# Channel stage: moments of two norms by five operations on eight columns of raw statistics, token record of 129 numbers

**Trace summary.** One profiled execution on the slowest core, in us unless ns is written; L12 is line 12 of the kernel. 1 busy time (PEld: TensorE's weight loads), 2 busy tenths in 40 slices (PEclk: granted clock), 3 DMA queues, 4 the chain that ended last, 5 costly groups with the idle time before them and its releaser, 6 DMA issues. The chain is left out here.

```text
span 5095.6 us, 77188 instructions
## 1 busy us (share of the span) xinstructions
PE 4345.3 (85%) x15937; PEld 2401.9 (47%) x15937; DVE 4018.8 (79%) x12720; ACT 1722.8 (34%) x3867; POOL 2082.0 (41%) x2516
## 2 busy tenths in 40 slices
PE   8999999999999999999997847777777777754777
PEld 4444444444444444444443315565565655622333
DVE  8998999999999999999987746778877787841444
ACT  2222222222222222222226735555555555620000
POOL 3333333333333333333320007777777777720000
PEclk9999999999999999999998978899998898967666
DMA  2333333333333333333349997777777786758999
GB/s 76 111 99 103 107 94 111 92 109 94 110 92 110 93 110 101 102 108 93 111 132 354 398 368 242 236 239 251 227 253 231 238 257 222 241 196 327 374 413 382
DMA packets 497497, 969.21 MB, mean 190 GB/s; under 512 B 111216, under 2 KB 117808, under 8 KB 484848
## 3 DMA queue, kind: packets, MB, share of 16 engines
q1 hardware_dynamic: 492528, 956.38, 56.3%
q0 software_dynamic: 4608, 9.58, 0.7%
HBM read 526.43 MB, written 439.35 MB: 190 GB/s over the span
## 5 line engine op out<-in xcount | busy, mean ns | idle before, releaser
L578 PE MATMUL psum<-basis,herm 128*128 128x512 f32 x4608 | 2148.2, 593 | 0.0
L578 PEld LDWEIGHTS psum<-basis,herm 128*128 128x128 f32 x4608 | 820.1, 191 | 738.4 <-issue 672.9
L734 DVE SCALAR_TENSOR_TENSOR basis<-z,basis 128x512 f32<-128x512 f32 x1792 | 1127.2, 675 | 0.0
L629 ACT ACTIVATE z<-psum 128x512 f32<-128x512 f32 x256 | 152.8, 597 | 1939.5 <-PE psum L564 1939.5
L657 POOL TENSOR_TENSOR rstd<-var_eps,minus_half 128x4 f32<-128x4 f32 x512 | 680.3, 1329 | 40.3
L655 POOL TENSOR_TENSOR var_eps<-moments,eps_t 128x4 f32<-128x4 f32 x256 | 140.9, 550 | 1340.9 <-DVE moments L712 952.0
L1082 PE MATMUL psum<-band,blur_in 128*128 128x320 f32 (+4 forms) x2944 | 655.5, 376 | 0.0
L1082 PEld LDWEIGHTS psum<-band,blur_in 128*128 128x128 f32 x2944 | 534.8, 206 | 111.1 <-issue 20.4
L1125 ACT ACTIVATE blur_in<-blur_in,shift_c,root 128x128 f32<-128x128 f32 x1024 | 421.3, 482 | 385.0 <-POOL shift_c L1194 384.8
L707 DVE BATCH_NORM_STATS2 sub_stats<-psum 128x6 f32<-128x128 f32 x2048 | 451.1, 281 | 3.3 <-PE psum L595 1.7
L1190 POOL TENSOR_TENSOR root<-var_sum,half 128x8 f32<-128x8 f32 (+1 forms) x263 | 424.4, 1614 | 1.7 <-POOL minus_c L1184 0.5
(11 more groups left out here) (140 smaller groups left out, 5281.5 us busy)
## 6 DMA issues: line engine op xcount, KB each, us to landing
chunk<-wx_dram SPq DMA_DIRECT2D x36, 2048.0 KB, 19.1
token_dram<-tokens SPq DMA_DIRECT2D x256, 260.0 KB, 5.0
x_in<-in_x_dram SPq DMA_DIRECT2D x256, 256.0 KB, 3.0
x_dram<-x SPq DMA_DIRECT2D x256, 256.0 KB, 2.0
rstd_rows<-rstd_dram SPq DMA_DIRECT2D x256, 256.0 KB, 3.4
wx_dram<-wx SPq DMA_DIRECT2D x32, 2048.0 KB, 6.6
y_dram<-chunk SPq DMA_DIRECT2D x32, 2048.0 KB, 18.6
x_ring<-x_dram SPq DMA_DIRECT2D x256, 256.0 KB, 4.2
```

The lines of the kernel that those rows point to most:

```text
L578: mm = pe.matmul(p_conv[c % 2][:], herm[:, k, :], basis[:, c % 2, k, :], start=(k == 0), stop=(k == DEG))
L734: dve.scalar_tensor_tensor(basis[:, k, d, :], z2[:, k, :], float(CENTRE[d]), basis[:, k, d - 2, :], ALU.subtract, ALU.mult).then_inc(basis ...
```

**Old kernel.**

| what | value |
|---|---|
| time, median of 3 (lowest to highest) | 5092.59 us (5091.95 to 5097.09) |
| profiled execution, its time and its span | 5097.26 us, 5095.6 us |
| busy over the span: PE, DVE, ACT, POOL | 4345.3, 4018.8, 1722.8, 2082.0 us |
| busy from 3500 to 4300 us of the span: PE, DVE, ACT, POOL | 611.25, 639.44, 453.49, 608.23 us |
| granted TensorE clock from 3500 to 4300 us | 0.89 of full speed |
| GpSimd waiting there for the moments of VectorE | 136.7 us |

**Reference program.**

```python
# x: 32 x 128 x 64 x 64; layer 0 leaves x (convolution part) and its token mixer's result
x = x + _L1_conv_ref(_ln_c(x), L1_conv_kernel)     # 4x4 blur of the channel norm, eps 1e-6
t = _to_tokens(x)                                  # tokens x 128 channels
t = t + _L1_ffn_ref(_ln_t(t), gate_w, gate_b, weight1, weight2)   # token norm, eps 1e-5
# in _L1_ffn_ref: logits = x @ gate_w.T + gate_b; softmax over the tokens of an image;
# the 8 best tokens of each of 64 experts are gathered and weighted; experts' outputs are added back
```

**Change tried.** Before, VectorE takes the four statistics of a turned tile (six numbers for each of four groups of 128) and combines them by four aggregates into mean and variance; it does so twice in a step, once for each norm. After, it takes the statistics of both tiles first, and then five operations on the 8 columns of both norms form, from the two halves' means and sums of squares, the difference of the halves' means, the sum of their squares, twice the mean (4 columns), the squared difference times 32, and the sum of squared distances. The factor 128 goes into the small constants, the band, the gates and the weights. GpSimd's negated mean comes ahead of its addition of eps, and waits for twice the mean alone. The record that is stored for a token drops its mean, and has 129 numbers in place of 130.

```diff
--- before.py
+++ after.py
@@ -286,18 +286,23 @@
         band = sb("band", [P, 6, IMG_W], scope=scope_c)
         x_ring = sb("x_ring", [P, PT, TOK], scope=scope_c)
         y_ring = sb("y_ring", [P, 4, T], scope=scope_c)
-        parts_c = sb("parts_c", [P, 2, SUB, 6], scope=scope_c)
+        parts = sb("parts", [P, 2, 2 * SUB, 6], scope=scope_c)
         both_eps = sb("both_eps", [P, 2 * SUB], scope=scope_c)
         eps_t8 = sb("eps_t8", [P, 8], scope=scope_c)
         half8 = sb("half8", [P, 8], scope=scope_c)
-        mom = sb("mom", [P, 2, 2 * SUB, 2], scope=scope_c)
+        apart = sb("apart", [P, 2 * SUB], scope=scope_c)
+        apart_sq = sb("apart_sq", [P, 2 * SUB], scope=scope_c)
+        within = sb("within", [P, 2 * SUB], scope=scope_c)
+        squares_c = sb("squares_c", [P, 2, 2 * SUB], scope=scope_c)
+        twice_mean = sb("twice_mean", [P, 2, SUB], scope=scope_c)
         var_sum = sb("var_sum", [P, 2, 2 * SUB], scope=scope_c)
         root = sb("root", [P, 4, 2 * SUB], scope=scope_c)
         minus_c = sb("minus_c", [P, 2, SUB], scope=scope_c)
         shift_c = sb("shift_c", [P, 4, SUB], scope=scope_c)
         blur_in = sb("blur_in", [P, 8, TOK], scope=scope_c)
-        parts_t = sb("parts_t", [P, 2, SUB, 6], scope=scope_c)
-        ROW = P + 2
+        minus_half_c = sb("minus_half_c", [P, SUB], scope=scope_c)
+        ROW = P + 1
+        ROOT_P = float(np.sqrt(P))
         tokens = sb("tokens", [P, 4, SUB, ROW], scope=scope_c)
         rows_c = sb("rows_c", [P, 2, TOK], scope=scope_c)
         logits = sb("logits", [P, 2, T], scope=scope_c)
@@ -332,6 +337,7 @@
         x2_turned = sem("x2_turned")
         parts_c_done = sem("parts_c_done")
         mom_c_ready = sem("mom_c_ready")
+        squares_ready = sem("squares_ready")
         var_ready = sem("var_ready")
         minus_ready = sem("minus_ready")
         root_ready = sem("root_ready")
@@ -343,7 +349,7 @@
         x3_stored = [sem(f"x3_stored{i}") for i in range(4)]
         x3_turned = sem("x3_turned")
         parts_t_done = sem("parts_t_done")
-        mom_t_ready = sem("mom_t_ready")
+        mom_step = sem("mom_step")
         tokens_ready = sem("tokens_ready")
         root_stored = sem("root_stored")
         rows_c_loaded = [sem(f"rows_c_loaded{i}") for i in range(2)]
@@ -1139,8 +1145,8 @@
                     act.activation(blur_in[:, n % 8, :], p_x2[n % 2], ACT.Copy).then_inc(x2_copied, 1)
                 if has(-2):
                     n = c - 2
-                    wait_c(act, mom_t_ready, r, n)
-                    act.activation(tokens[:, n % 4, :, P:P + 2], mom[:, n % 2, SUB:2 * SUB, :], ACT.Copy)\
+                    wait_c(act, squares_ready, r, n + 7)
+                    act.activation(tokens[:, n % 4, :, P], squares_c[:, n % 2, SUB:2 * SUB], ACT.Copy)\
                        .then_inc(tokens_ready, 1)
                 if pair is not None and m == EXP_AT:
                     exponentials(1)
@@ -1162,26 +1168,25 @@
                 pool.memset(m[:], 0.0).then_inc(diag_step, 1)
                 pool.wait_ge(diag_step, 2 * k + 1)
 
-                pool.affine_select(out=m[:], in_=m[:], compare_op=ALU.not_equal, fill=1.0, base=shift + 1,
+                pool.affine_select(out=m[:], in_=m[:], compare_op=ALU.not_equal, fill=ROOT_P, base=shift + 1,
                                    pattern=[[-1, 4], [1, IMG_W]], channel_multiplier=-1).then_inc(diag_step, 1)
 
-            for tile, part, value in ((both_eps, slice(0, SUB), 1e-6), (both_eps, slice(SUB, 2 * SUB), 1e-5),
-                                      (eps_t8, slice(0, 8), 1e-5), (half8, slice(0, 8), -0.5)):
+            for tile, part, value in ((both_eps, slice(0, SUB), P * 1e-6), (both_eps, slice(SUB, 2 * SUB), P * 1e-5),
+                                      (eps_t8, slice(0, 8), P * 1e-5), (half8, slice(0, 8), -0.5),
+                                      (minus_half_c, slice(0, SUB), -0.5)):
                 pool.memset(tile[:, part], value).then_inc(diag_step, 1)
-            pool.wait_ge(diag_step, 8)
+            pool.wait_ge(diag_step, 9)
 
             def step(r, c, has):
                 if has(-2) or has(5):
 
                     k = c % 2
                     lo, hi = (0 if has(5) else SUB), (2 * SUB if has(-2) else SUB)
-                    if has(-2):
-                        wait_c(pool, mom_t_ready, r, c - 2)
                     if has(5):
                         wait_c(pool, mom_c_ready, r, c + 5)
-                    pool.tensor_tensor(var_sum[:, k, lo:hi], mom[:, k, lo:hi, 1], both_eps[:, lo:hi], ALU.add).then_inc(var_ready, 1)
-                    if has(5):
-                        pool.tensor_tensor(minus_c[:, k, :], mom[:, k, 0:SUB, 0], minus_one[:], ALU.mult).then_inc(minus_ready, 1)
+                        pool.tensor_tensor(minus_c[:, k, :], twice_mean[:, k, :], minus_half_c[:], ALU.mult).then_inc(minus_ready, 1)
+                    wait_c(pool, squares_ready, r, c + 5)
+                    pool.tensor_tensor(var_sum[:, k, lo:hi], squares_c[:, k, lo:hi], both_eps[:, lo:hi], ALU.add).then_inc(var_ready, 1)
                     if has(1) and (not isinstance(r, int) or c >= -1):
                         alone(pool, blur_in_ready, 2 * PT * r + c + 2)
                     if not isinstance(r, int) or c >= 6:
@@ -1218,7 +1223,7 @@
                             in_offset=bass.IndirectOffsetOnAxis(ap=row[:, k:k + 1], axis=0)).then_inc(rows_landed, 16)
                 if pair is not None and m == CHOSEN_AT:
                     alone(pool, rows_landed, 8 * 16 * (pair + 1))
-                    pool.tensor_tensor(chosen_var[:], chosen_rows[:, :, P + 1], eps_t8[:], ALU.add).then_inc(chosen_step, 1)
+                    pool.tensor_tensor(chosen_var[:], chosen_rows[:, :, P], eps_t8[:], ALU.add).then_inc(chosen_step, 1)
                     pool.wait_ge(chosen_step, 2 * pair + 1)
                     pool.tensor_tensor(chosen_root[:], chosen_var[:], half8[:], ALU.pow).then_inc(chosen_step, 1)
 
@@ -1228,7 +1233,7 @@
             dve.wait_ge(gates_turned, 1)
             dve.tensor_copy(gates_t[:], banks[0][:, 0:E]).then_inc(gates_copied, 1)
             dve.wait_ge(gates_turned, 2)
-            dve.tensor_copy(gates_c[:], banks[1][:, 0:E]).then_inc(gates_copied, 1)
+            dve.tensor_scalar(gates_c[:], banks[1][:, 0:E], ROOT_P, None, ALU.mult).then_inc(gates_copied, 1)
             dve.wait_ge(diag_step, 4)
             dve.tensor_copy(diags[IMG_W:P, :, :], diags_low[IMG_W:P, :, :]).then_inc(gates_copied, 1)
             dve.wait_ge(c_loaded, 80)
@@ -1248,20 +1253,42 @@
                 dve.memset(image_base[half * E:(half + 1) * E, :], float(half * T)).then_inc(masked, 2)
             dve.wait_ge(masked, 4)
 
-            def token_moments(r, n, given, src, parts, parts_done, k, first, ready, used):
+            def token_parts(r, n, given, src, half, done):
+
                 wait_c(dve, given, r, n)
                 for j in range(SUB):
-                    ins = dve.bn_stats(parts[:, n % 2, j, :], src[:, j * P:(j + 1) * P])
-                ins.then_inc(parts_done, 1)
-                for s, ahead, per in used:
-                    wait_c(dve, s, r, n - 2 + ahead, per=per)
-                if not isinstance(r, int) or n >= 2:
+                    ins = dve.bn_stats(parts[:, n % 2 if half else (n + 1) % 2, half * SUB + j, :], src[:, j * P:(j + 1) * P])
+                ins.then_inc(done, 1)
+
+            def token_moments(r, c, has):
+
+                k = c % 2
+                lo, hi = (0 if has(5) else SUB), (2 * SUB if has(-2) else SUB)
+                at = slice(lo, hi)
+                if has(-2):
+                    wait_c(dve, parts_t_done, r, c - 2)
+                if has(5):
+                    wait_c(dve, parts_c_done, r, c + 5)
+                wait_c(dve, squares_ready, r, c + 4)
+                dve.sem_inc(passed, 1)
+                dve.tensor_tensor(apart[:, at], parts[:, k, at, 1], parts[:, k, at, 4], ALU.subtract).then_inc(mom_step, 1)
+                dve.tensor_tensor(within[:, at], parts[:, k, at, 2], parts[:, k, at, 5], ALU.add).then_inc(mom_step, 1)
+                if has(5):
+                    wait_c(dve, minus_ready, r, c + 3)
+                    dve.tensor_tensor(twice_mean[:, k, :], parts[:, k, 0:SUB, 1], parts[:, k, 0:SUB, 4], ALU.add).then_inc(mom_c_ready, 1)
+                wait_c(dve, mom_step, r, c + 5, per=3, sub=1)
+                dve.sem_inc(passed, 1)
+                dve.scalar_tensor_tensor(apart_sq[:, at], apart[:, at], float(P // 4), apart[:, at], ALU.mult, ALU.mult)\
+                   .then_inc(mom_step, 1)
+                if has(-2):
+                    wait_c(dve, tokens_ready, r, c - 4, per=2)
+                wait_c(dve, var_ready, r, c + 3)
+                if has(5):
+                    wait_c(dve, mom_c_ready, r, c + 5)
                     dve.sem_inc(passed, 1)
-                wait_c(dve, parts_done, r, n)
+                wait_c(dve, mom_step, r, c + 5, per=3, sub=3)
```

(16 more changed lines are left out.)

**Effect.** Run time went up by 1.2%.

The kernel became slower: 5155.72 us (median; 5155.21 to 5162.46) against 5093.14 us before, a ratio of 1.0125 with a 95% interval of 1.0112 to 1.0138. That is 63 us more, all of it in the channel stage: from the first blur addition to the last one the profiled execution takes 1470 us in place of 1405 us.

The account below looks back on a forecast made before the run. VectorE, 639 of 800 us busy, was taken to pace most steps; 13 us from its tail and some 5 us on GpSimd, about 16 us with two thirds to all passing through, gave 5077 us, range 5045 to 5103 us.

Parts of the forecast that it names:

- The price of an operation: VectorE's new tail in the channel stage: five operations of about 156 ns each, 0.37 us for five starts.
- the tail of five operations: VectorE, each channel-stage step: 0.83 us in place of 0.88 us, saving some 0.05 us a step, 13 us in 256 steps.
- the last sum: End of VectorE's tail: 0.22 us, as it must see the square end and pass another semaphore.
- The prediction's slower case: VectorE's tail: waits between five dependent operations cost 0.2 us each, tail 1.05 us, about 5135 us; chance of slower 0.17.
- Who sets the pace: Channel stage: VectorE, 639 of 800 us busy, sets the pace of most steps, ahead of TensorE and GpSimd at about 610.
- The gain on GpSimd: Negated mean runs inside GpSimd's wait for the moments: roots and shifts about 0.2 us earlier, a tenth counted, some 5 us.
- The token record of 129 numbers: The shorter record stored for a token: counted as nothing.

**Why the prediction was wrong.**

The prediction was 5077 us, 16 us faster; the time rose by 63 us to 5155.72 us. The main cause is that VectorE's new small operations have two inputs in SBUF, and those that start during GpSimd's 512-column addition are held until it ends: with reductions over one input in their place, as many and with the same waits (the subtraction and the squaring left out; called the one-input kernel below), the kernel took 5121 us, so the holds cost 34 of the 63 us.

- **The price of an operation.** The five operations were put at about 156 ns each, by the time of one eight-column product in the trace of before. That product never met GpSimd's addition. In the kernel after, the first of the five takes 465 ns on average over the stage and up to 1.51 us; where it is held, it ends some 0.03 us past the end of that addition. This is the step that failed: the tail of five operations was estimated at 0.83 us, and its median is 1.41 us (on average 1.61 us, other waits included). The Trainium skill states the rule (SBUF — State Buffer, section Who interferes with whom): a VectorE instruction with two SBUF inputs contends with a GpSimd instruction that reads SBUF. The traces agree for GpSimd's 512-column addition. Aggregates and reductions, with one input, kept their 150 to 180 ns beside it. The traces of the root, in the last section, do not agree.
- **The waits in the tail.** Without any hold, in the one-input kernel, the tail typically takes 1.06 us, not 0.83 us. For the last sum, with the end of the square and one more semaphore, the prediction allowed 0.22 us; the gap ahead of this sum alone is 0.35 us. In the code several waits stand between the two; that they make the gap is not shown. The eight aggregates that were removed had typically taken 0.88 us. The prediction's slower case, waits that stretch the tail to 1.05 us for a time of about 5135 us, thus had the size of the tail without holds, but with that tail the kernel took 5121 us; the larger part of the loss is the hold, which that case doesn't have.
- **Who sets the pace.** The prediction took VectorE, the busiest engine, for the one that sets most steps. Two runs speak against it. With the order of statistics and aggregates alone changed in the kernel before, VectorE's aggregates with their gaps took 86 us less and the time stayed (ratio 0.9991); with a one-input sum added in each step it had 38 us more to do and the time stayed (0.9997). GpSimd's way to the root bears on the time more directly: with its two small operations, addition of eps and negated mean, exchanged in the kernel before, and nothing else, the time rose by 33 us. How it does so is not shown: the loss is spread unevenly, 55 of 262 steps growing by over 0.3 us and 59 shrinking.
- **The gain on GpSimd.** The roots were to come 0.2 us earlier, because the negated mean runs inside a wait. They come later: from the last statistics to the root a waiting step took 0.92 us before, 1.50 us with one-input operations, and 1.95 us after (medians). The sum of squares is the last thing to arrive, and the negated mean no longer stands between the addition of eps and the root; there GpSimd is now idle for 21.8 us over the stage, where it was idle for 1.7 us.
- **Why the hold weighs so much here.** An operation with two inputs added to the kernel before was held for 58 us in all, and the time rose by only 0.06%, within its interval. There nothing but four aggregates stood between it and GpSimd's next step, and the root started 0.70 us (median) after the addition that had held it. In the kernel after, the held operation heads the chain that GpSimd waits for, and it is GpSimd's own addition that holds it: addition ends, 1.22 us (median) of VectorE's tail and GpSimd's addition of eps, root, shift, next addition. Half of the steps, 131 of 262, take 4.4 to 4.85 us; the same steps took 3.80 us (median) before. This reading of the loop comes from the timeline; whether a hold elsewhere in the tail would cost the same wasn't tried.
- **What stays open.** The cause of the other 28 us isn't shown. The longer way from statistics to root is the likeliest. Exchanging GpSimd's two operations costs 33 us by itself in the kernel before, but undoing that in the one-input kernel gave nothing back (5131 us against 5121 us); GpSimd's wait for the moments grew from 247.0 to 272.0 us instead. How the 28 us divide between the tail's waits and GpSimd's order wasn't separated further. The token record of 129 numbers wasn't tried by itself: its stores landed 5.6 us after issue in the kernel after and 5.5 us in the one-input kernel, in place of 5.0 us (medians), and no engine is seen to wait long for them; the gathers' 975 ns on GpSimd in place of 1044 ns say little, as they took 1009 ns in the kernel before with GpSimd's order changed alone.

**What to carry to other kernels.**

Count the inputs of a small VectorE operation that lie in SBUF before you price it by its size: with two of them it can last until a long GpSimd addition beside it ends, and a one-input form (a reduction over an interleaved tile, an aggregate) did not here. Such a hold costs time where the next engine waits for what stands behind it: added where only four aggregates followed, 58 us of it changed nothing. Where a step is a loop of engines, follow the time from the arrival of the data to the operation that the next engine waits for, rather than the number of instructions on the busiest engine: eight independent aggregates beat five dependent operations here. A small operation that seems to lie on the path may be filling a wait for free, as the negated mean may have done ahead of the root: moving it cost 33 us.

**What the runs showed of the hardware.**

The hold isn't bound to small operations or to sums. The kernel before already had a few: its mask over 1,024 columns, which takes 1.22 us undisturbed, met GpSimd's addition now and then. Timeline of the kernel before:

```profile
4035.87 1.54 POOL L1206 TENSOR_TENSOR x_ring<-x_ring,y_ring 128x512 f32<-128x512 f32 x1
4035.92 2.56 DVE L1294 SCALAR_TENSOR_TENSOR prob<-logits,prob 128x1024 f32<-128x1024 f32 x1
```

It started 0.05 us behind the addition and took 2.56 us. GpSimd's root, which also reads two SBUF tiles and lasts longer, holds nothing of the kind. Timeline of the kernel after:

```profile
3794.42 1.70 POOL L1195 TENSOR_TENSOR root<-var_sum,half 128x8 f32<-128x8 f32 x1
...
3795.69 1.22 DVE L1321 SCALAR_TENSOR_TENSOR prob<-logits,prob 128x1024 f32<-128x1024 f32 x1
3796.20 0.77 POOL L1199 TENSOR_TENSOR shift_c<-minus_c,root 128x4 f32<-128x4 f32 x1
```

The mask starts 0.43 us before the root ends and keeps its 1.22 us, and `apart` took at most 0.17 us in the 16 steps in which it ran in the midst of a root. The Trainium skill (SBUF — State Buffer, section SBUF: two separate sides) speaks of a lock for the whole instruction; for this root of eight columns the traces show none that lasts as long as the instruction does.

The last line shows the hold the other way round. GpSimd's shift, 0.20 us by its median, started under the mask, took 0.77 us and ended 0.06 us after the mask. The same stands in 22 steps of the kernel after, with up to 0.88 us for a shift, and in 10 of the kernel before, with up to 1.25 us: there VectorE's operation holds GpSimd's.
